# A four-layer graph network on one core: node features first, the first normalisation ahead of the choice of paths

**Profiler page.** The page is one execution under the profiler, slowest core; times in us unless marked ns, Lnnn a source line. Parts: engine busy times, 40 slices in busy tenths (PEclk is TensorE's granted clock), DMA queues, the critical chain, the costliest instruction groups (busy, mean ns, idle before and its releaser), DMA issues.

```text
span 11445.3 us, 120283 instructions
## 1 busy us (share of the span) xinstructions
PE 6020.4 (53%) x29884; PEld 4915.5 (43%) x29884; DVE 4679.2 (41%) x11086; ACT 2127.1 (19%) x5726; POOL 8402.1 (73%) x8331
## 2 busy tenths in 40 slices
PE   1455554535555555666666666344444445555556
PEld 1444444434444444544444454333333333333334
DVE  4444444412333333778888888122222222222222
ACT  1000000000000001566656665000000001111111
POOL 1777777767777775888888887677777767777775
PEclk9666666656666665555555555555655555666666
DMA  3111111112222221111111111111111111111111
GB/s 39 28 30 29 30 30 29 30 45 58 59 57 59 58 58 41 35 37 37 36 37 37 36 37 35 25 29 28 28 28 28 29 29 33 33 33 33 33 33 37
DMA packets 564019, 420.52 MB, mean 37 GB/s; under 512 B 387497, under 2 KB 430349, under 8 KB 563805
## 3 DMA queue, kind: packets, MB, share of 16 engines
q0 software_dynamic: 266240, 354.95, 14.6%
q1 hardware_dynamic: 297565, 63.57, 2.9%
HBM read 386.36 MB, written 31.53 MB: 37 GB/s over the span
## 4 chain that ended last, share of the span: by engine, by line
POOL 70%; issue 25%; PE 1%; DVE 1%; SPq 1%; ACT 1%; DMA 0%; POOLq 0%; DVEq 0%; ACTq 0%
POOL ringS L764 36%; POOL dstI L764 18%; POOL srcI L764 17%; PE psB L1102 1%; PE psC L1102 0%; PE psC L1111 0%; ACT L847 0%; SPq L470 0%; SPq L510 0%; PE psA L1102 0%; SPq L479 0%; POOLq L318 0%; DVE dstI L1699 0%; POOLq L804 0%; POOLq L317 0%
## 5 line engine op out<-in xcount | busy, mean ns | idle before, releaser
L764 POOL DMA_INDIRECT ringS<-tab_h,ixS x3328 | 3146.3, 945 | 1375.6 <-issue 1012.6
L1102 PE MATMUL psA<-onehot,msg 128*64 128x128 f32 x6656 | 1490.8, 417 | 1031.4 <-DVE onehot L1445 824.2
L1445 DVE TENSOR_TENSOR acc<-acc,psA 64x128 f32 (+2 forms) x1040 | 293.7, 282 | 4167.3 <-PE psA L1102 4149.5
L1102 PE MATMUL psA<-onehot,ringS 128*65 128x128 f32 (+2 forms) x4992 | 1120.2, 417 | 1630.0 <-DMA ringS<-tab_h,ixS 940.9
L764 POOL DMA_INDIRECT srcI<-tab_h,ixS x1664 | 1575.1, 947 | 506.9 <-issue 506.9
L764 POOL DMA_INDIRECT dstI<-tab_h,ixS x1664 | 1572.3, 945 | 507.0 <-issue 507.0
L1102 PEld LDWEIGHTS psA<-onehot,msg 128*64 128x64 f32 x6656 | 1347.3, 225 | 1287.0 <-issue 1275.9
L1102 PEld LDWEIGHTS psA<-onehot,ringS 128*65 128x65 f32 (+2 forms) x4992 | 1030.1, 259 | 1697.4 <-issue 1697.3
L764 POOL DMA_INDIRECT ringS<-tab_sheaf,ixS x832 | 1049.0, 1261 | 334.6 <-issue 253.2
L1445 DVE TENSOR_TENSOR onehot<-psD,rel 128x1024 f32<-128x1024 f32 x832 | 1014.7, 1220 | 248.4 <-issue 248.4
L1102 PE MATMUL psA<-onehot,dstI 128*65 128x128 f32 (+2 forms) x2496 | 561.2, 417 | 780.9 <-DMA dstI<-tab_h,ixS 437.6
(11 more groups left out here) (217 smaller groups left out, 8611.7 us busy)
## 6 DMA issues: line engine op xcount, KB each, us to landing
ringS<-tab_h,ixS POOLq DMA_INDIRECT x3328
srcI<-tab_h,ixS POOLq DMA_INDIRECT x1664
dstI<-tab_h,ixS POOLq DMA_INDIRECT x1664
ringS<-tab_sheaf,ixS POOLq DMA_INDIRECT x832
attr<-in_edge_attr SPq DMA_DIRECT2D x207, 64.0 KB, 1.8
srcI<-tab_sheaf,ixS POOLq DMA_INDIRECT x416
dstI<-tab_sheaf,ixS POOLq DMA_INDIRECT x416
tab_h<-dstI SPq DMA_DIRECT2D x50, 128.0 KB
```

What stands on the lines that cost most here:

```text
L764: pool.indirect_dma_start(slot, None, table[:, :], bass.IndirectOffsetOnAxis(ap=index, axis=0))\
L1102: return nc.tensor.matmul(out_, lhsT, rhs, start=start, stop=stop)
L1445: return v.tensor_tensor(out_, a, b, op)
```

**Timings so far.**

| what | us |
|---|---|
| time, median of 3 (lowest to highest) | 11,441.18 (11,433.11 to 11,443.97) |
| the profiled execution: its own time / its span | 11,447.08 / 11,445.3 |
| busy share of the span: GpSimd, TensorE, VectorE, ScalarE | 73%, 53%, 41%, 19% |
| mean granted TensorE clock | 0.615 |
| chain that ended last: GpSimd / issue | 70% / 25% |
| head: SyncE's queue has issued `src`, `dst` | 1.4 to 32.5 |
| head: `x` | 33.1 to 48.4 |
| head: weights | 48.4 to 77.6 |
| head: spreading `w2bd` and `webd` / storing relative positions | 78.5 to 89.0 / 89.0 to 100.6 |
| head: VectorE's index arithmetic (operations of 1,664 elements, the two-input ones 1.88 us) | 34.6 to 54.5 |
| head: VectorE clears `hT` and `acc` (10.72 us each) | 103.8 to 127.9 |

**Computes.**

```python
def reference(x, src, dst, edge_attr_16, ...):
    edge_index = jnp.stack([src, dst])
    h = jnp.maximum(_layernorm(x, axis=-1), 0.0)      # (x - m) / sqrt(v + 1e-5)
    x = x + _L0_gnn_ref(h, edge_index, ...)           # two SAGE convolutions: mean of h[src] by dst, matmuls
    h = jnp.maximum(_layernorm(x, axis=-1), 0.0)
    x = x + _L1_gnn_ref(h, edge_index, ...)           # sheaf: a 4x4 rotation pair per edge, sum by dst
    h = jnp.maximum(_layernorm(x, axis=-1), 0.0)
    x = x + _L2_gnn_ref(h, src, dst, ...)             # linear on [h_dst, h_src - h_dst], mean by dst
    h = jnp.maximum(_layernorm(x, axis=-1), 0.0)
    return x + _L3_gnn_ref(h, edge_index, edge_attr_16, ...)   # GIN with edge features, batch norm
```

**Modification.** SyncE loads `x` first, in five pieces with a semaphore each, then `dst`, `src` and the weights. VectorE normalises 13 chunks of 8 blocks in straight-line code ahead of the choice of paths, with two buffers (`xc0`, `hrow0`), the variance of chunk c+1 ahead of the rows of chunk c; the window arithmetic stands behind chunks 5 and 6, the source bits behind chunk 8. ScalarE takes the square roots, copies the turned rows into `hT` and issues the stores into `tab_h0` from its own queue. GpSimd waits for those stores before the branch. `hT` isn't cleared any more; `acc` is cleared by ScalarE in 25 copies, behind the copies of the relative positions. The spreading of weight rows and the stores of relative positions (`spread_rows`) stand behind the branch, on the sorted path behind the first loads of `ixS`. The same normalisation is taken out of both paths. Each pass is as it was.

```diff
@@ sync
+            for (b0, b1), done in zip(PIECES, x_in):
+                full = min(b1, nfull)
+                if full > b0:
+                    sp.dma_start(X[:, b0:full, :], x[b0 * P:full * P, :].rearrange("(b p) f -> p b f", p=P)).then_inc(done, 16)
...
+            for t, a, done in ((dstI[:, 0:NG * UT], dst, dst_in), (srcI[:, 0:NG * UT], src, src_in)):
...
@@ sync, sorted path
+                sp.wait_ge(src_in, 16 * (1 + bool(ETAIL // UT) + bool(ETAIL % UT)))
                 sp.dma_start(tab_src[:, 0:NG * UT], srcI[:, 0:NG * UT]).then_inc(src_stored, 16)
                 sp.dma_start(tab_src[:, NG * UT:(NG + 4) * UT], srcI[:, 0:4 * UT]).then_inc(src_stored, 16)
-                with sp.Fori(0, NCH) as j:
-                    store_h0(j, B)
                 sp.wait_ge(src_stored, 32)
                 for k in range(2):
                     sp.dma_start(ixS[k][:, :], tab_src[:, k * 4 * UT:(k + 1) * 4 * UT]).then_inc(index_ready[k], 16)
+                spread_rows()
                 edges(SAGE0, None, store_h1, None)
@@ gpsimd
+            for k in range(2):
+                pool.wait_ge(stored0[k], 16 * ((len(SPANS) + 1 - k) // 2))
@@ scalar
+            def keep_h0(c):
+                b, n = SPANS[c]
+                act.wait_ge(ln_T0, c + 1)
+                copy(hT[0:C, b * P:(b + n) * P], turn0[c % 2][0:C, 0:n * P]).then_inc(kept0, 1)
+                act.wait_ge(ln_0, c + 1)
+                act.dma_start(tab_h0[b * P:(b + n) * P, :].rearrange("(b p) f -> p b f", p=P), hrow0[c % 2][:, 0:n, :])\
+                    .then_inc(stored0[c % 2], 16)
+            for c, (b, n) in enumerate(SPANS):
+                act.wait_ge(var0, c + 1)
+                nc.scalar.activation(ln0[c % 2][:, 2, 0:n], ln0[c % 2][:, 1, 0:n], ACT.Sqrt).then_inc(std0, 1)
+                if c:
+                    keep_h0(c - 1)
+            keep_h0(len(SPANS) - 1)
+            act.wait_ge(weights_in, 16 * WEIGHTS)
+            nc.scalar.activation(coef[:, :], coef[:, :], ACT.Tanh).then_inc(tanh_done, 1)
             for c in range(NRT):
                 act.wait_ge(rel_turned, c + 1)
                 if c >= 2:
                     act.wait_ge(rel_stored[c % 2], 16 * (c // 2))
...
+            for j in range(NCH):
+                last = copy(acc[:, chunk(j)], zero[:, :].to_broadcast([P, GC]))
+            last.then_inc(acc_cleared, 1)
@@ vector
+            first_variance(0)
+            for c in range(len(SPANS)):
+                if c + 1 < len(SPANS):
+                    first_variance(c + 1)
+                first_rows(c)
+                if c == EARLY:
+                    destinations()
+                if c == EARLY + 1:
+                    windows_start()
+                if c == min(EARLY + 3, len(SPANS) - 1):
+                    source_bits()
+                if c == len(SPANS) - 1:
+                    dve.wait_ge(off_summed, 1)
+                    v.tensor_scalar(flagI[:, :], psA[:, 512:513], 1.0, None, ALU.min).then_inc(prepared, 1)
...
-            ch.add(v.memset(hT[:, :], 0.0))
-            ch.add(v.memset(acc[:, :], 0.0))
...
+            dve.wait_ge(acc_cleared, 1)
```

More of the change, by code:

```diff
@@ L224, in gnn_kernel @@
         iotaP = psD[:, 640:640 + P]
-        relF = acc[:, 2 * NG * UT:3 * NG * UT]
         relT = [hreT[:, k * (P // 2):(k + 1) * (P // 2)].bitcast(BF16) for k in range(2)]
-        dstF, winF = acc[:, 0:NG * UT], acc[:, NG * UT:NG * UT + NG]
+        dstF, relF, offs, real, bits = (acc[:, k * NG * UT:(k + 1) * NG * UT] for k in range(5))
+        winF = acc[:, 5 * NG * UT:5 * NG * UT + NG]
         NLATE = OCT * CI
-        limit = acc[:, 3 * NG * UT:3 * NG * UT + NLATE]
+        limit = acc[:, 5 * NG * UT + NG:5 * NG * UT + NG + NLATE]
+        SPANS = [(b, min(UT, NB - b)) for b in range(0, NB, UT)]
+        QUARTER = 3 * UT
+        PIECES = [(b, min(b + QUARTER, NB)) for b in range(0, NB, QUARTER)]
+        xc0 = [onehot[1][:, k * 4:(k + 1) * 4, :].rearrange("p b (c f) -> p (b c) f", f=C) for k in range(2)]
+        hrow0 = [ringS[0][:, k * 4:(k + 1) * 4, :].rearrange("p b (c f) -> p (b c) f", f=C) for k in range(2)]
+        sq0 = ringS[1][:, 0:4, :].rearrange("p b (c f) -> p (b c) f", f=C)
+        ln0 = [ringS[1][:, 4 + k, 0:4 * UT].rearrange("p (k b) -> p k b", b=UT) for k in range(2)]
+        turn0 = [psC, psB]
+        EARLY = min(5, len(SPANS) - 2)
         def blocks(t, width, pitch=None):
@@ L236, in blocks @@
             return t[:, 0:UB * pitch].rearrange("p (b f) -> p b f", f=pitch)[:, :, 0:width]
+        WEIGHTS = 25 + 2 * D + 2 * UT
         def pair(name):
             return [sem(f"{name}{h}") for h in range(2)]
-        padded, indices_in, x_in = sem("padded"), sem("indices_in"), sem("x_in")
+        padded, src_in, dst_in = sem("padded"), sem("src_in"), sem("dst_in")
+        x_in = [sem(f"x_in{k}") for k in range(len(PIECES))]
+        bits_ready, acc_cleared = sem("bits_ready"), sem("acc_cleared")
         cleared, weights_in, rows_spread = sem("cleared"), sem("weights_in"), sem("rows_spread")
@@ L283, in gnn_kernel @@
             "hid": (1, 2), "hid_T": (1, 2), "hid_T_copied": (1, 2), "outed": (2,),
-            "var": (0, 2, 3, 4), "std": (0, 2, 3, 4), "ln": (0, 2, 3, 4), "ln_T": (0, 2, 3, 4),
-            "ln_T_copied": (0, 2, 3, 4), "xf_T": (2,), "xf_T_copied": (2,), "table_mm": (2,), "table_dve": (2,),
+            "var": (2, 3, 4), "std": (2, 3, 4), "ln": (2, 3, 4), "ln_T": (2, 3, 4),
+            "ln_T_copied": (2, 3, 4), "xf_T": (2,), "xf_T_copied": (2,), "table_mm": (2,), "table_dve": (2,),
             "table_act": (2,), "parts": (2,), "loop_msg": (2,), "loop_T": (2,), "loop_T_copied": (2,),
@@ L289, in gnn_kernel @@
         node = {name: sem(name) for name in USES}
+        var0, std0, ln_0, ln_T0, kept0 = (sem(n) for n in ("var0", "std0", "ln_0", "ln_T0", "kept0"))
+        stored0 = [sem(f"stored0{k}") for k in range(2)]
         xr_in = sem("xr_in")
@@ L302, in stores @@
         def stores(path, k, j):
-            return j * (16 * path.stores[k]) + 16 * NCH * sum(path.stores[:k])
+            return j * (16 * path.stores[k]) + 16 * NCH * sum(path.stores[1:k])
         def gathers(k, i):
@@ L461, in _ @@
         def _(sp):
-            for t, a, n in ((srcI[:, 0:NG * UT], src, 1), (dstI[:, 0:NG * UT], dst, 2)):
-                sp.wait_ge(padded, n)
+            sp.wait_ge(padded, 3)
+            for (b0, b1), done in zip(PIECES, x_in):
+                full = min(b1, nfull)
+                if full > b0:
+                    sp.dma_start(X[:, b0:full, :], x[b0 * P:full * P, :].rearrange("(b p) f -> p b f", p=P)).then_inc(done, 16)
+                if ntail and b0 <= nfull < b1:
+                    sp.dma_start(X[0:ntail, nfull, :], x[nfull * P:N, :]).then_inc(done, 16)
+            for t, a, done in ((dstI[:, 0:NG * UT], dst, dst_in), (srcI[:, 0:NG * UT], src, src_in)):
                 v = t.rearrange("p (g u) -> p g u", u=UT)
-                sp.dma_start(v[:, 0:GFULL, :], a[0:GFULL * GE].rearrange("(g p u) -> p g u", p=P, u=UT))\
-                    .then_inc(indices_in, 16)
+                sp.dma_start(v[:, 0:GFULL, :], a[0:GFULL * GE].rearrange("(g p u) -> p g u", p=P, u=UT)).then_inc(done, 16)
                 q, r = divmod(ETAIL, UT)
@@ L470, in _ @@
                     sp.dma_start(v[0:q, GFULL, :],
-                                 a[GFULL * GE:GFULL * GE + q * UT].rearrange("(p u) -> p u", u=UT))\
-                        .then_inc(indices_in, 16)
+                                 a[GFULL * GE:GFULL * GE + q * UT].rearrange("(p u) -> p u", u=UT)).then_inc(done, 16)
                 if r:
                     sp.dma_start(v[q:q + 1, GFULL, 0:r],
[L475 to L479, removed]
+                                 a[GFULL * GE + q * UT:E].rearrange("(p u) -> p u", p=1)).then_inc(done, 16)
             def same(a, parts, n):
@@ L508, in _, with spread_rows @@
             loads += [(b2row[:, u * NPAR:(u + 1) * NPAR], same(mlp2_b, 1, NPAR)) for u in range(2 * UT)]
+            assert len(loads) == WEIGHTS
             for t, a in loads:
                 sp.dma_start(t, a).then_inc(weights_in, 16)
[L511 to L521, removed]
+            def spread_rows():
+                sp.wait_ge(weights_in, 16 * len(loads))
+                for u in range(UT):
+                    sp.dma_start(w2bd[u * H:(u + 1) * H, u * NPAR:(u + 1) * NPAR], w2T[:, :]).then_inc(rows_spread, 16)
+                    sp.dma_start(webd[u * EDIM:(u + 1) * EDIM, u * C:(u + 1) * C], weT[:, :]).then_inc(rows_spread, 16)
+                for c in range(NRT):
+                    sp.wait_ge(rel_copied, c + 1)
+                    n = min(P, NG * UT - c * P)
+                    sp.dma_start(tab_rel[c * P:c * P + n, :], relT[c % 2][0:n, :]).then_inc(rel_stored[c % 2], 16)
+                for k in range(min(2, NRT)):
+                    sp.wait_ge(rel_stored[k], 16 * ((NRT + 1 - k) // 2))
             def table(t, j):
@@ L528, in store @@
```

(136 more changed lines are left out.)

**Predicted.** GpSimd's back-to-back gathers bound the kernel, after a serial head of 240.7 us. First gather 150 us earlier, less one stall of 6 to 8 us, nets about 142 us: 11,299 us; predicted 11,300 us, range 11,282 to 11,332 us.

**Outcome.** Run time went down by 1.3%.

The changed kernel takes 11,292.54 us (median of 4, 11,285.48 to 11,300.54) against 11,440.81 us (median of 4): a ratio of 0.9872, 95% interval 0.9854 to 0.9889, 148 us less. Measured once more beside other runs of the kernel before, it took 11,305.76 us against 11,445.63 us, ratio 0.9878 (0.9862 to 0.9895), 140 us less. The profiled execution took 11,290.51 us, its span is 11,288.7 us.

What follows compares the result with a forecast made beforehand.

Steps and rivals of the forecast that it cites:

- the head adds to the time one for one: GpSimd's 240.7 us wait before its first gather is a serial sum; what shortens it comes off the end.
- the 105 us of chunks behind the flag: 25 node chunks at 4.2 us each, between the choice of paths and the first index load, go.
- flag forecast near 83 us: VectorE's flag in the head: 13 chunks take 54 us from about 9 us on, plus 18 us of index arithmetic.
- first gather 93: GpSimd's first gather: flag, 7.3 us store of source indices, 2.3 us load of ixS; 150 us earlier.
- VectorE in the pass at 130: VectorE starts the pass near 130 us, after the stores of relative positions (22 us) and ScalarE's 25 clears of acc.
- first sums 139: First sums of the first pass come near 139 us, with 3.65 us of TensorE.
- stall 6 to 8 us: GpSimd's four ring slots last 40 us, to 133 us; it then stalls once for 6 to 8 us.
- The chunk of 4.3 us: VectorE's normalisation: five 512-element operations near 0.69 us each and some small ones make 4.3 us a chunk.
- the 11,300 us forecast: Whole kernel: predicted time 11,300 us, range 11,282 to 11,332 us; chance of faster 0.96.
- The way that was named to a smaller gain: ScalarE's row stores queue behind index loads until 48 us: flag slips to about 113 us, gain falls to some 115 us.
- The way that was named to a slower kernel: ScalarE's late spreading and clearing hold first sums beyond 280 us: about 11,470 us; chance of slower 0.02.

**Why the prediction was right.**

The main cause of the outcome is that GpSimd's first gather starts 152.7 us earlier, at 90.6 us instead of 243.2 us, because the head ahead of it got shorter: 105 us of node chunks behind the flag became 52 us ahead of it, and the clears and the spreading of weights left the stretch ahead of the flag. The first of these two is the larger: alone it gave 103 us, the second 37 us. Behind the first gather the passes kept their pace, and one stall of 7.5 us gives a part back. That leaves 145 us, and 140 and 148 us were measured.

- That the head adds to the time one for one was forecast, and holds. With the loads of x put back behind those of the indices alone, the first chunk, the flag and the first gather all came 29 us later and the kernel took 11,333.6 us, 28 and 41 us more than the changed kernel's 11,305.8 and 11,292.5 us. Passes 2, 4 and 5 kept their length within 2.3 us in every variant.
- That the 105 us of chunks behind the flag would go, and be the larger part, holds. Before, VectorE waited 26.9 us for the destinations, 35.6 us for the spread weights and 9.4 us for a coefficient ahead of the flag, and behind the flag 25 chunks of 4.2 us stood alone. With the features loaded first and the normalisation moved, and clears and spreading left in place, the flag stayed at 128 us, the first gather came at 137.0 us, and the kernel took 11,342.9 us, 103 us less. With everything but the normalisation it took 11,409.3 us, 37 us less. The two sum to 140 us. The normalisation also shrank: 27.5 of its 105 us had been waits for square roots, and the same straight-line code in chunks of 4 blocks took 68 us, in chunks of 8 blocks 52 us.
- The sizes: flag forecast near 83 us, measured 80.7; first gather 93, measured 90.6; VectorE in the pass at 130, measured 128.7; first sums 139, measured 137.2; stall 6 to 8 us, measured 7.5. The chunk of 4.3 us was scaled from operations of 256 and 1,664 elements to one of 512, 0.69 us, and the trace has 0.69 us and 4.0 to 4.2 us a chunk. Two of the sums are not complete as they stand: the terms for the flag, 9 us ahead of the first chunk, 54 us of chunks and 18 us of index arithmetic, make 81 us and not 83, and between VectorE's start in the pass at 130 us and the first sums at 139 us only 3.65 us of TensorE are named; the trace has 4.7 us of VectorE's work and waits between its start and TensorE's (128.69 to 133.42 us).
- That the time came within 6 to 8 us of the 11,300 us forecast is in part luck: pass 3, which the sum leaves as it was, took 2,666.7 us before, and 2,653.3 and 2,679.4 us in two profiles of the changed kernel.
- The stall was forecast as a loss that stays. It does: with 21 of ScalarE's 25 clears moved into its wait of 17 us, VectorE entered the pass at 118 us, the stall was gone, and pass 1 was 7.5 to 11.4 us shorter than in the two profiles of the changed kernel.
- The way that was named to a smaller gain, ScalarE's stores held up behind the index loads until 48 us, did not come about: the first store, issued at 18.8 us in the middle of those loads, had landed 5.38 us later, the last but two, issued at 77.8 us, 2.59 us later, and all 13 landed within 2.3 to 5.4 us. The Trainium skill, page "DMA: Bandwidth & Descriptors", section "Issuing engines are not separate DMA queues", says that transfers of different issuing engines share the 16 DMA engines and interleave there; these numbers agree with it in that no store was held up until the loads were done.
- The way that was named to a slower kernel, first sums held back beyond 280 us, did not come about either: they ended at 137 us. The 11,470 us given for it has no working. In the kernel before, GpSimd's fifth group began at 283.3 us, so sums at 280 us would only have brought the old time back.
- Not in the forecast: the size of the chunks matters by itself. With 25 chunks of 4 blocks in the same place the first gather came 21 us later than with 13 of 8.
- Not in the forecast either: the next limit is near. With everything but the normalisation the flag fell at 69.8 us, yet SyncE, which issued weights until 77.9 us, began the store of the source indices only at 81.5 us; in the changed kernel it began at 84.6 us. A still shorter normalisation would have won 3 us more at most, an estimate from these two times.

The chain of the changed kernel in its first 145 us (start, us, what) has the first store and the last but two that are named above:

```profile
18.77 5.38 DMA tab_h<-ringS
...
77.77 2.59 DMA tab_h<-ringS
```

What stays open is pass 3, whose length went from 2,653 to 2,699 us through the kernels measured, and from 2,653 to 2,679 us in two executions of the same changed kernel. It is why the profiled span fell by 156.6 us and not by 145 us: that profile has the short pass 3. That it is also why one set of runs gave 148 us and the other 140 us is likely but not shown, since pass 3 is known only of the profiled executions.

**What to carry to other kernels.**

When one engine runs back to back from its first instruction to the end, look for that first instruction's releaser and count the head as a serial sum: each microsecond there was one at the end here, but for what a stall behind it gave back. Look then at which engine waits in that head, for what, and bring forward work that needs only data which can be loaded first; here 52 us of arithmetic went ahead of the flag, where VectorE had waited 72 us. And follow what the move pushes behind the new start: a buffer of four slots hid 40 us of late clears, and the part beyond it came back as a stall, which another order on ScalarE, with the clears inside its wait, took away.

**What the runs showed of the hardware that was not expected.**

- ScalarE loads an activation table ahead of each square root in the loop, 1.28 us, and VectorE waits 1.13 us for that square root instead of 0.27 us in the first chunk; in the straight-line code of the changed kernel none is loaded between the chunks. The Trainium skill, page "ScalarE: Activation LUTs", section "What ACT_TABLE_LOAD costs", gives 1283 ns for the load, which the trace agrees with, and about 1380 ns more for a drain. The trace shows no such addition: in the kernel before, a load that began at 225.14 us, 0.02 us behind the end of ScalarE's last operation, was followed by its square root at 226.43 us. The load ahead of the hyperbolic tangent in the changed kernel shows none either: it began at 82.58 us, the tangent at 83.87 us.

```profile
225.14 1.28 ACT L847 ACT_TABLE_LOAD   x1
226.43 0.21 ACT L847 ACTIVATE lnS<-lnS 128x4 f32<-128x4 f32 x1
```

- The third pass varied by 26 us between two executions of the same kernel, at the same mean granted clock (0.58), and GpSimd's own gather times made up nearly all of it.
